# Graph attention with a mixture of experts: split probabilities in four places instead of eight

## The chip, the core and the metric

The kernel runs on one core of a Trainium2 chip. The metric is the device time of one execution in microseconds; before the change the median of three runs is 1801.49 (1799.87 to 1801.79). The engines named here: TensorE (PE in the rows) multiplies, VectorE (DVE) and ScalarE (ACT) work on elements, GpSimd (POOL) and SyncE (SP) issue most DMAs; ACT issues some too. Each engine takes its own instructions in order and waits for the others by semaphores.

## The reference

N = 4096 rows of D = 512; one attention layer masked by a graph, then a layer of 8 experts of which each row uses 2, each with a residual.

```python
q = _layernorm(x) @ Wq.T + bq;  k = key @ Wk.T + bk;  v = value @ Wv.T + bv
scores = einsum('nd,md->nm', q, k) / 4096 ** 0.5
adj_scores = scores * adj
adj_scores = where(abs(adj_scores) < 1e-05, -1e9, adj_scores)
x = x + (softmax(adj_scores) @ v) @ Wm.T + bm
...
gate = softmax(_layernorm(x) @ Wg + bg);  top_k(gate, 2), normalized
x = x + sum over the two experts of gate * (_layernorm(x) @ We[e].T + be[e])
```

## The kernel before

Products are near fp32: each operand is split into an fp16 half and the fp16 remainder, and a product is three fp16 matmuls (high-high, high-low, low-high). Keys and values are laid out once (8 groups of 512), with the weights folded in. Then 32 row tiles of 128 rows go through attention, and last come 78 blocks of 128 routed rows through the experts.

**A row tile t** has 8 chunks c of 512 columns (CW). Its steps: TensorE makes scores(t, c) in one of four banks; `times_adj` (L1173, VectorE) adds a row constant and multiplies with adj into one of two places `s_adj`; `absolute` (L865, ScalarE) writes |s| to `w`; `mask` (L1180, L1183, VectorE) puts -1e9 where it is tiny and takes the maximum; after chunk 7 `softmax_bias` (L1191) gives the bias. `exponent` (ScalarE) then makes two exponents of a chunk: L873 in fp32 into one of two places `prob`, with a row sum, and L878 in fp16 into `p_split[c]`. `low_half` (L1195, VectorE) writes fp32 less fp16 beside it. `turn_probs` (SP, L518) transposes `p_split[c]` by a DMA into one of four places `pT`, which is free when the value product of four chunks ago is done (`pv_mm`). `times_values` (L1670 to L1672, TensorE) multiplies pT with the values into one bank, over all chunks of the tile. `residual` (L1215, VectorE) divides by the sum and adds x; it counts `x1_done`, for which chunk 0 of the next tile's `times_values` waits, since the bank is one.

**The order is written out by hand** in a function `attend` for each engine, and the tiles are staggered: while TensorE makes scores(t, .), the exponents, halves and transposes are those of tile t-1 and the residual is that of t-2. TensorE's order in tile t is scores 0 and 1; value product 6 of t-2; scores 2; value product 7 of t-2; scores 3; value product 0 of t-1; scores 4; and so on in turn up to value product 5 of t-1. Beside this run the splitting of expert weights in pieces (tiles 2 to 17), the routing of rows (layer norm, gate, ranks, scatter into regions in DRAM called `slots`), and from tile 20 on the transposing of routed rows out of DRAM (L536). Before tile 20 and near the end SP fills the ends of the regions with pad rows (`pad_regions`, L584), from a constant in SBUF, `pad_row`.

SP's queue in tile t holds, in this order: transposes 0 and 1 of t-1, (from tile 20 on a block out of DRAM,) loads of adj for chunks 4 and 5 of t (each after `times_adj` of four chunks ago), transpose 2, load 6, transpose 3, the residual's transfers, load 7, transposes 4 to 7 with the loads of the next tile between them.

Of the kernel before, what the change touches and what calls it, by code (L numbers as in the profile page):

```python
# [5 lines left out]
F32 = mybir.dt.float32  # L6
F16 = mybir.dt.float16
# [5 lines left out]
P = 128  # L13
# [6 lines left out]
def graph_attention_moe_kernel(nc, x, adj, keyT, valueT, Wq, bq, Wk, bk, Wv, bv, WmT, bm, Wg, bg, WeT, be, outs):  # L20
# [45 lines left out]
    BEHIND = 3  # L66
    ADJ, PTR, SB, LAG = 4, 4, 4, 2
    GATE_STEPS, PICK_STEPS, SLOT_STEPS = 9, 2, 5
# [8 lines left out]
    PRIMED = 16  # L77
    SS = WS * float(N) ** 0.5
    assert D == 512 and GW == 512 and SS == 1024.0

# [3 lines left out]
    with ctx:  # L84
        def sb(name, shape, dt):
            return ctx.enter_context(nc.sbuf_tensor(name, shape, dt))
# [25 lines left out]
        def carve(words):  # L112
# [18 lines left out]
            "p (i h k n) -> p i h k n", i=2, h=2, k=KC)  # L131
        bk_wide, bv_wide = (b_wide[:, i] for i in range(2))


        taken[0] = 0
        w = carve(N)
        p_split = carve(N).bitcast(F16).rearrange("p (c h n) -> p c (h n)", c=C, h=2)
        adj_in = carve(ADJ * CW).rearrange("p (c n) -> p c n", c=ADJ)
        pT = carve(PTR * MT * P).bitcast(F16).rearrange("p (b f n) -> p b f n", b=PTR, f=2 * MT)
        s_adj = carve(2 * CW).rearrange("p (b n) -> p b n", b=2)  # L140
        prob = carve(2 * CW).rearrange("p (b n) -> p b n", b=2)
        q_in = carve(KC * P).bitcast(F16).rearrange("p (h k n) -> p h k n", h=2, k=KC)
# [27 lines left out]
        tokT = carve(YB * KC * P).bitcast(F16).rearrange("p (b h k n) -> p b h k n", b=YB, h=2, k=KC)  # L170
        y_tmp = carve(2 * D).rearrange("p (b d) -> p b d", b=2)
        assert taken[0] <= 12288
# [3 lines left out]
        adj_at = 2 * N  # L176
        tok_in = [work[:, at:at + ROW] for at in (adj_at, adj_at + ROW_AT, adj_at + 2 * ROW_AT, 12288)]
        tok_in += [moe_words[:, at:at + ROW] for at in range(RING * D, RING * D + (TOKS - YB) * ROW_AT, ROW_AT)]
        row_last = moe_words[:, RING * D + (TOKS - YB) * ROW_AT:RING * D + (TOKS - YB) * ROW_AT + ROW]
        assert len(tok_in) == TOKS and adj_at + 3 * ROW_AT <= adj_at + ADJ * CW <= 12288  # L180

# [44 lines left out]
        row_ids = sb("row_ids", [P, TH], F32)  # L226
        pad_row = sb("pad_row", [P, ROW], F32)
        region_start = sb("region_start", [P, E], F32)
# [219 lines left out]
        def _(sp):  # L448
# [35 lines left out]
            sp.wait_ge(r_done, G * GT)  # L484
            sp.dma_start(q_in, q_dram[0]).then_inc(q_loaded, 16)
            for c in range(ADJ):
                sp.dma_start(adj_in[:, c, :], adj_tiles[0, :, c * CW:(c + 1) * CW]).then_inc(adj_loaded[c], 16)
# [23 lines left out]
            def turn_probs(t, c):  # L511

                sp.wait_ge(p_lo, t * C + c + 1)
                settle()
                if not (is0(t) and c < PTR):
                    sp.wait_ge(pv_mm, t * C + c - PTR + 1)
                settle()
                sp.dma_start_transpose(pT[:, c % PTR, :, :], p_split[:, c, :]).then_inc(pT_loaded[c % PTR], 16)  # L518

# [59 lines left out]
            def pad_regions(h):  # L579

                sp.wait_ge(tables_done, h + 1)
                for e in range(E):
                    at = sp.value_load(pad_at[0:1, h, e:e + 1], min_val=0, max_val=(DUMMY - 1) * P)
                    sp.dma_start(slots[h][bass.ds(at, P), :], pad_row[:, :]).then_inc(padded[h], 16)  # L584

# [7 lines left out]
            attend_io(TH + 2, 1)  # L593
            attend_io(TH + 3, 1)
            pad_regions(0)
            attend_io(TH + 4, 1, turns=True)
# [26 lines left out]
            def load_bias(e):  # L623

                sp.wait_ge(exp_done, (T - 1) * C + e + 1)
                sp.wait_ge(p_hi, (T - 1) * C + e + 1)
# [3 lines left out]
            for b in range(RING):  # L630
                sp.wait_ge(y_added[b], PRIMED)
            sp.wait_ge(slotted, 32 * TH)
# [174 lines left out]
        def _(act):  # L807
# [20 lines left out]
            def project(g, last=False):  # L828
# [15 lines left out]
                for j in range(KC):  # L844
# [4 lines left out]
                    if j == 0 and not is0(g):  # L849
                        act.wait_ge(q_stored, g * 16)  # L850
                    nc.scalar.activation(q_out[:, :, 0, j, :], mm_bank(j).rearrange("p (t n) -> p t n", t=GT),
                                         ACT.Identity, bias=u_col[:, j:j + 1]).then_inc(proj_hi, 1)
# [8 lines left out]
            def absolute(t, c):  # L861
                act.wait_ge(s_read, t * C + c + 1)
                if not is0(t):
                    act.wait_ge(p_hi, t * C - C + c + 1)
                nc.scalar.activation(w[:, c * CW:(c + 1) * CW], s_adj[:, c % 2, :], ACT.Abs).then_inc(abs_done, 1)  # L865

            def exponent(t, c):

                if c == 0:
                    act.wait_ge(bias_done, t + 1)  # L870
                if not (is0(t) and c < 2):
                    act.wait_ge(p_lo, t * C + c - 1)
                nc.scalar.activation(prob[:, c % 2, :], w[:, c * CW:(c + 1) * CW], ACT.Exp,  # L873
                                     bias=exp_bias[:, :], scale=1.0 / SS,
                                     accum_out=sum_part[:, c:c + 1]).then_inc(exp_done, 1)
                if not is0(t):
                    act.wait_ge(pT_loaded[c % PTR], (t - 1) * 16 * (C // PTR) + 16 * (c // PTR + 1))
                nc.scalar.activation(p_split[:, c, 0:CW], w[:, c * CW:(c + 1) * CW], ACT.Exp,  # L878
                                     bias=exp_bias[:, :], scale=1.0 / SS).then_inc(p_hi, 1)

# [31 lines left out]
            def attend(t, routes, splits=False, stores=False):  # L912
# [13 lines left out]
                if last:  # L926
                    load_expert(1)
                for c in range(5, C):
                    exponent(t - 1, c)
                absolute(t, 2)  # L930
                if splits:
                    piece_high(t - 2, 0)
                absolute(t, 3)
                if last:
                    load_expert(2)
# [90 lines left out]
        def _(dve):  # L1026
# [165 lines left out]

            def low_half(t, c):
                dve.wait_ge(p_hi, t * C + c + 1)
                nc.vector.tensor_tensor(p_split[:, c, CW:2 * CW], prob[:, c % 2, :], p_split[:, c, 0:CW],  # L1195
                                        ALU.subtract).then_inc(p_lo, 1)
# [201 lines left out]
            def attend(t, h=None, counts=False, spreads=False):  # L1398
# [12 lines left out]
                mask(t, 1)  # L1411
                low_half(t - 1, 5)
                low_half(t - 1, 6)
                times_adj(t, 2)
                low_half(t - 1, 7)
                mask(t, 2)
# [399 lines left out]
```

## Time and profile before

| | us |
|---|---|
| median of the runs | 1801.49 |
| span of the profiled execution | 1802.0 |
| TensorE busy | 1767.0 (98%) |
| VectorE busy | 1173.9 (65%) |
| ScalarE busy | 724.2 (40%) |
| GpSimd busy | 253.8 (14%) |
| DMA, mean rate | 174 GB/s |

All durations below are those of the profiled execution. The chain of work that ended last is TensorE for 91% of the span. Matmuls are pipelined, one starts some 0.22 us after the one before, while its own row says 0.38; a wait is the gap that a row gives in brackets, with what ended it.

### The profile page before, as it was taken

What the parts mean: (1) busy time and instruction counts of PE and PEld (TensorE: products, weight loads), DVE (VectorE), ACT (ScalarE), POOL (GpSimd) and SP (SyncE); (2) the same over time, 40 slices, a digit from 0 to 9 for tenths busy, and PEclk for the clock granted to TensorE, in tenths of its full rate; (3) what the DMA queues carried; (4) which work ended last, traced back from release to release, by engine and by line L of the source; (5) the groups of instructions that cost most, each with busy time, mean ns of one, the idle gap of its engine ahead of it and who ended that gap; (6) DMA issues with size and microseconds to landing.
All of it is one profiled execution on the core that took longest, in us unless ns stands there. A gap on an engine that the chain in (4) does not pass through costs nothing.

```text
span 1802.0 us, 33037 instructions
## 1 busy us (share of the span) xinstructions
PE 1767.0 (98%) x8614; PEld 820.4 (46%) x8614; DVE 1173.9 (65%) x3161; ACT 724.2 (40%) x1406; POOL 253.8 (14%) x285
## 2 busy tenths in 40 slices
PE   8999999999999999999999999999999999899996
PEld 3444444444444444444444444444444444344553
DVE  6888766666666666666666766666666666363542
ACT  4444444444444434434444343333333344123432
POOL 2000000101000000000011000000000000145565
PEclk9999999999999999999999999999999999999998
DMA  6455456677777777667676687777777778999997
GB/s 211 164 187 187 158 133 149 152 169 167 165 163 167 167 163 167 158 162 166 155 164 145 166 192 179 182 170 173 171 178 177 169 182 256 213 230 256 192 165 100
DMA packets 479308, 313.95 MB, mean 174 GB/s; under 512 B 366481, under 2 KB 382865, under 8 KB 479250
## 3 DMA queue, kind: packets, MB, share of 16 engines
q1 hardware_dynamic: 441650, 249.76, 58.0%
q0 software_dynamic: 16864, 38.35, 10.8%
q10 hardware_dynamic: 20736, 25.18, 4.8%
q8 instruction: 22, 0.36, 0.1%
q14 instruction: 36, 0.29, 0.1%
HBM read 151.10 MB, written 76.37 MB: 126 GB/s over the span
## 4 chain that ended last, share of the span: by engine, by line
PE 91%; DMA 3%; issue 3%; DVE 1%; POOL 1%; ACT 1%; SPq 0%; POOLq 0%; DVEq 0%; ACTq 0%
PE ps L1557 18%; PE ps L1559 18%; PE ps L1558 18%; PE ps L1670 11%; PE ps L1671 11%; PE ps L1672 11%; DMA work<-work 1%; DMA out<-val_region,tok_ids 1%; PE ps L1744 1%; PE ps L1614 1%; DMA work<-q_scratch 0%; DMA turned_rows<-work 0%; DVE work L1173 0%; PE ps L1680 0%; POOL out L723 0%
## 5 line engine op out<-in xcount | busy, mean ns | idle before, releaser
L1557 PE MATMUL ps<-key_region,work 128*128 128x512 f16 (+1 forms) x1220 | 462.4, 379 | 0.5 <-DMA work<-q_scratch 0.5
L1558 PE MATMUL ps<-key_region,work 128*128 128x512 f16 (+1 forms) x1220 | 462.4, 379 | 0.0
L1559 PE MATMUL ps<-key_region,work 128*128 128x512 f16 (+1 forms) x1220 | 462.4, 379 | 0.0
L1670 PE MATMUL ps<-val_region,work 128*128 128x512 f16 x1024 | 388.6, 379 | 12.1 <-DMA work<-work 10.2
L865 ACT ACTIVATE work<-work 128x512 f32<-128x512 f32 x256 | 161.3, 630 | 567.0 <-DVE work L1173 566.5
L1671 PE MATMUL ps<-val_region,work 128*128 128x512 f16 x1024 | 388.7, 380 | 0.0
L1672 PE MATMUL ps<-val_region,work 128*128 128x512 f16 x1024 | 388.5, 379 | 0.0
L1173 DVE SCALAR_TENSOR_TENSOR work<-ps,r_cur,work 128x512 f32<-128x512 f32 x256 | 191.8, 749 | 151.2 <-PE ps L1559 137.2
L1195 DVE TENSOR_TENSOR work<-work 128x512 f16<-128x512 f32 x256 | 176.4, 690 | 75.9 <-ACT work L878 75.8
L873 ACT ACTIVATE work<-work,exp_bias 128x512 f32<-128x512 f32 x256 | 181.4, 709 | 72.0 <-DVE exp_bias L1191 55.4
L1183 DVE CUSTOM_DVE_ANT_0 work<-work 128x512 f32<-128x512 f32 x256 | 177.3, 693 | 49.5 <-DVE work L1180 47.7
L1559 PEld LDWEIGHTS ps<-key_region,work 128*128 128x128 f16 x1220 | 119.4, 98 | 144.0
L1557 PEld LDWEIGHTS ps<-key_region,work 128*128 128x128 f16 x1220 | 119.4, 98 | 142.5 <-issue 4.1
L1558 PEld LDWEIGHTS ps<-key_region,work 128*128 128x128 f16 x1220 | 119.4, 98 | 138.6
L878 ACT ACTIVATE work<-work,exp_bias 128x512 f16<-128x512 f32 x256 | 180.7, 706 | 2.2 <-DMA work<-work 2.2
L1180 DVE TENSOR_SCALAR work<-work 128x512 f32<-128x512 f32 x256 | 109.2, 426 | 108.7 <-ACT work L865 103.9
L1670 PEld LDWEIGHTS ps<-val_region,work 128*128 128x128 f16 x1024 | 100.0, 98 | 130.3 <-DMA work<-work 11.4
L1672 PEld LDWEIGHTS ps<-val_region,work 128*128 128x128 f16 x1024 | 100.2, 98 | 121.4 <-issue 0.8
L1671 PEld LDWEIGHTS ps<-val_region,work 128*128 128x128 f16 x1024 | 100.1, 98 | 112.0 <-issue 0.6
L750 POOL COPY work<-gate 128x1 f32<-128x1 f32 x62 | 19.7, 317 | 870.1 <-DVE slots_u L1304 762.5
L786 POOL DMA_INDIRECT out<-val_region,tok_ids x78 | 120.8, 1549 | 86.4 <-DMA out<-val_region,tok_ids 47.2
L1004 ACT ACTIVATE val_region<-work,tok_gates 128x512 f32<-128x512 f32 x78 | 56.3, 722 | 158.2 <-DVE work L1509 131.9
(208 smaller groups left out, 1673.7 us busy)
## 6 DMA issues: line engine op xcount, KB each, us to landing
work<-in_adj SPq DMA_DIRECT2D x256, 256.0 KB, 3.0
turned_rows<-work SPq DMA_DIRECT2D x33, 256.0 KB
work<-in_valueT SPq DMA_DIRECT2D x8, 1024.0 KB, 6.7
work<-in_x SPq DMA_DIRECT2D x8, 1024.0 KB, 5.3
work<-in_keyT SPq DMA_DIRECT2D x8, 1024.0 KB, 5.4
q_scratch<-work SPq DMA_DIRECT2D x8, 1024.0 KB, 5.1
work<-q_scratch SPq DMA_DIRECT2D x32, 256.0 KB, 2.8
work<-in_x SPq DMA_DIRECT2D x32, 256.0 KB, 3.1
```

The source lines that it names most:

```text
L865: nc.scalar.activation(w[:, c * CW:(c + 1) * CW], s_adj[:, c % 2, :], ACT.Abs).then_inc(abs_done, 1)
L873: nc.scalar.activation(prob[:, c % 2, :], w[:, c * CW:(c + 1) * CW], ACT.Exp, bias=exp_bias[:, :], scale=1.0 / SS, accum_out=sum_part[:, c ...
L878: nc.scalar.activation(p_split[:, c, 0:CW], w[:, c * CW:(c + 1) * CW], ACT.Exp, bias=exp_bias[:, :], scale=1.0 / SS).then_inc(p_hi, 1)
L1173: nc.vector.scalar_tensor_tensor(s_adj[:, c % 2, :], s_bank(c), r_cur[:, :], adj_in[:, c % ADJ, :], ALU.add, ALU.mult).then_inc(s_read, 1)
L1183: nc.vector.tensor_tensor_reduce(out=masked, in0=s_adj[:, c % 2, :], in1=masked, scale=1.0, scalar=-3.0e38, op0=ALU.add, op1=ALU.max, accu ...
L1195: nc.vector.tensor_tensor(p_split[:, c, CW:2 * CW], prob[:, c % 2, :], p_split[:, c, 0:CW], ALU.subtract).then_inc(p_lo, 1)
L1557: nc.tensor.matmul(bank, st[0], mv[0], start=(k == 0), stop=False)
L1558: nc.tensor.matmul(bank, st[0], mv[1], start=False, stop=False)
L1559: last = nc.tensor.matmul(bank, st[1], mv[0], start=False, stop=(k == n - 1))
L1670: nc.tensor.matmul(bank, st[0], mv[0], start=first, stop=False)
L1671: nc.tensor.matmul(bank, st[0], mv[1], start=False, stop=False)
L1672: last = nc.tensor.matmul(bank, st[1], mv[0], start=False, stop=final)
```

## The change

`p_split` has four places (PS) instead of eight. The two exponents change places: the fp16 one comes first, into place c % 4, and waits there until the transpose has emptied the place four chunks ago; the fp32 one writes over its scores in `w`, and `prob` is gone. `low_half` reads `w` and waits for both exponents; `absolute` of the next tile, which overwrites `w`, waits for `low_half`. Exponent 7 moves behind `absolute` 3, `times_adj` 2 moves ahead of `low_half` 6, and `low_half` 7 behind `mask` 3. `pad_row` lies in the region of `q_out` until ScalarE first writes there, and `pad_regions` copies the pads from the dummy rows of `slots`, DRAM to DRAM. Regions of the work buffer move; 14 KB of each partition are left unused. In the diff's core, places of other regions and asserts are left out:

```diff
-    ADJ, PTR, SB, LAG = 4, 4, 4, 2
+    ADJ, PTR, PS, SB, LAG = 4, 4, 4, 4, 2
...
+        pad_row = q_out.rearrange("p t h k n -> p (t h k n)").bitcast(F32)[:, 2 * KC * P:2 * KC * P + ROW]
...
-        p_split = carve(N).bitcast(F16).rearrange("p (c h n) -> p c (h n)", c=C, h=2)
+        p_split = carve(PS * CW).bitcast(F16).rearrange("p (c h n) -> p c (h n)", c=PS, h=2)
...
-        prob = carve(2 * CW).rearrange("p (b n) -> p b n", b=2)
...
-                sp.dma_start_transpose(pT[:, c % PTR, :, :], p_split[:, c, :]).then_inc(pT_loaded[c % PTR], 16)
+                sp.dma_start_transpose(pT[:, c % PTR, :, :], p_split[:, c % PS, :]).then_inc(pT_loaded[c % PTR], 16)
...
-                    sp.dma_start(slots[h][bass.ds(at, P), :], pad_row[:, :]).then_inc(padded[h], 16)
+                    sp.dma_start(slots[h][bass.ds(at, P), :], slots[h][DUMMY * P:(DUMMY + 1) * P, :]).then_inc(padded[h], 16)
...
+                    if j == 0 and is0(g):
+                        for b in range(RING):
+                            act.wait_ge(y_added[b], PRIMED)
...
-                    act.wait_ge(p_hi, t * C - C + c + 1)
+                    act.wait_ge(p_lo, t * C - C + c + 1)
...
-                if not (is0(t) and c < 2):
-                    act.wait_ge(p_lo, t * C + c - 1)
-                nc.scalar.activation(prob[:, c % 2, :], w[:, c * CW:(c + 1) * CW], ACT.Exp,
-                                     bias=exp_bias[:, :], scale=1.0 / SS,
+                if not (is0(t) and c < PS):
+                    act.wait_ge(pT_loaded[c % PTR], t * 16 * (C // PTR) + 16 * (c // PTR))
+                weights = w[:, c * CW:(c + 1) * CW]
+                nc.scalar.activation(p_split[:, c % PS, 0:CW], weights, ACT.Exp,
+                                     bias=exp_bias[:, :], scale=1.0 / SS).then_inc(p_hi, 1)
+                nc.scalar.activation(weights, weights, ACT.Exp, bias=exp_bias[:, :], scale=1.0 / SS,
                                      accum_out=sum_part[:, c:c + 1]).then_inc(exp_done, 1)
-                if not is0(t):
-                    act.wait_ge(pT_loaded[c % PTR], (t - 1) * 16 * (C // PTR) + 16 * (c // PTR + 1))
-                nc.scalar.activation(p_split[:, c, 0:CW], w[:, c * CW:(c + 1) * CW], ACT.Exp,
-                                     bias=exp_bias[:, :], scale=1.0 / SS).then_inc(p_hi, 1)
...
-                for c in range(5, C):
+                for c in range(5, C - 1):
                     exponent(t - 1, c)
                 absolute(t, 2)
...
                 absolute(t, 3)
+                exponent(t - 1, C - 1)
...
             def low_half(t, c):
+                dve.wait_ge(exp_done, t * C + c + 1)
                 dve.wait_ge(p_hi, t * C + c + 1)
-                nc.vector.tensor_tensor(p_split[:, c, CW:2 * CW], prob[:, c % 2, :], p_split[:, c, 0:CW],
+                nc.vector.tensor_tensor(p_split[:, c % PS, CW:2 * CW], w[:, c * CW:(c + 1) * CW], p_split[:, c % PS, 0:CW],
...
                 low_half(t - 1, 5)
+                times_adj(t, 2)
                 low_half(t - 1, 6)
-                times_adj(t, 2)
-                low_half(t - 1, 7)
                 mask(t, 2)
...
                 mask(t, 3)
+                low_half(t - 1, 7)
```

ScalarE in the loop over the tiles, before: the exponents 5, 6 and 7 of tile t-1 (L873 in fp32, L878 in fp16) and then absolute(t, 2) (L865).

```order
L873 ACTIVATE work,sum_part<-work,exp_bias 128x512 [waits p_lo]
L878 ACTIVATE work<-work,exp_bias 128x512 [waits pT_loaded1]
L872 REGISTER_ALU
L873 ACTIVATE work,sum_part<-work,exp_bias 128x512 [waits p_lo]
L878 ACTIVATE work<-work,exp_bias 128x512 [waits pT_loaded2]
L872 REGISTER_ALU
L873 ACTIVATE work,sum_part<-work,exp_bias 128x512 [waits p_lo]
L878 ACTIVATE work<-work,exp_bias 128x512 [waits pT_loaded3]
L862 REGISTER_ALU
L864 REGISTER_ALU [waits s_read]
L865 ACTIVATE work<-work 128x512 [waits p_hi]
```

The same place after (L881 in fp16, L883 in fp32, L872 absolute); what `pT_loaded` is waited for is now the transpose of the same tile, four chunks back.

```order
L881 ACTIVATE work<-work,exp_bias 128x512 [waits pT_loaded1]
L883 ACTIVATE work,sum_part<-work,exp_bias 128x512
L881 ACTIVATE work<-work,exp_bias 128x512 [waits pT_loaded2]
L883 ACTIVATE work,sum_part<-work,exp_bias 128x512
L869 REGISTER_ALU
L871 REGISTER_ALU [waits s_read]
L872 ACTIVATE work<-work 128x512 [waits p_lo]
```

Exponent 7 has left this place, and exponent 6 stands right ahead of absolute(t, 2), first in its pair the one that waits for pT_loaded2.

VectorE in the same loop, before: low_half 6 (L1195), times_adj(t, 2) (L1173), low_half 7, mask(t, 2) (L1180, L1183), residual (L1215).

```order
L1195 TENSOR_TENSOR work<-work 128x512 [waits p_hi]
L1171 REGISTER_ALU
L1173 SCALAR_TENSOR_TENSOR work<-ps,r_cur,work 128x512 [waits adj_loaded2,s_mm]
L1194 REGISTER_ALU
L1195 TENSOR_TENSOR work<-work 128x512 [waits p_hi]
L1180 TENSOR_SCALAR work<-work 128x512 [waits abs_done]
L1183 ISA work,max_part<-work 128x512 [waits mask_done]
L1183 ISA max_part 128x1
L1212 ISA [waits inv_done,xc_done]
L1214 REGISTER_ALU [waits pv_mm]
L1215 SCALAR_TENSOR_TENSOR work<-ps,inv_sum,work 128x512 [waits x1_stored]
```

And after, from times_adj(t, 2) (L1179) over low_half 6 (L1202) and mask(t, 2) (L1186, L1189) to the residual (L1222):

```order
L1179 SCALAR_TENSOR_TENSOR work<-ps,r_cur,work 128x512 [waits adj_loaded2,s_mm]
L1200 REGISTER_ALU
L1202 TENSOR_TENSOR work<-work 128x512 [waits p_hi,exp_done]
L1186 TENSOR_SCALAR work<-work 128x512 [waits abs_done]
L1189 ISA work,max_part<-work 128x512 [waits mask_done]
L1189 ISA max_part 128x1
L1219 ISA [waits inv_done,xc_done]
L1221 REGISTER_ALU [waits pv_mm]
L1222 SCALAR_TENSOR_TENSOR work<-ps,inv_sum,work 128x512 [waits x1_stored]
```

times_adj(t, 2) has moved ahead of low_half 6, low_half 7 is gone from here, and the residual still stands behind low_half 6 and mask(t, 2).

## Rows read from the trace of the kernel before

**Rows 1.** Windows: us, then busy time of PE, PEld, DVE, ACT, POOL, clock, DMA

```profile
250.00:940.00 690.00, 690.00 (x3340) 313.87 (x3338) 470.39 (x1294) 292.39 (x624) 54.16 (x76) 1.00 0.70 163
1067.00:1486.00 419.00, 418.47 (x2025) 190.02 (x2024) 271.73 (x756) 165.94 (x343) 37.37 (x50) 1.00 0.77 176
```

**Rows 2.** Timeline (start, us, instruction) and landing of transpose 2, tile 13

```profile
741.82 0.66 SPq L518 DMA_TRANSPOSE work<-work  x1
DMA to landing us min/median/max: 3.5/3.5/3.5
742.31 0.71 ACT L873 ACTIVATE work<-work,exp_bias 128x512 f32<-128x512 f32 x1
743.02 0.70 ACT L878 ACTIVATE work<-work,exp_bias 128x512 f16<-128x512 f32 x1
745.22 0.63 ACT L865 ACTIVATE work<-work 128x512 f32<-128x512 f32 x1 [0.18 <-DVE work L1173]
745.88 0.43 DVE L1180 TENSOR_SCALAR work<-work 128x512 f32<-128x512 f32 x1
747.12 0.75 DVE L1215 SCALAR_TENSOR_TENSOR work<-ps,inv_sum,work 128x512 f32<-128x512 f32 x1
748.01 0.38 PE L1670 MATMUL ps<-val_region,work 128*128 128x512 f16 x1
```

**Rows 3.** Timeline of TensorE, the value product's start in tile 20

```profile
1041.90 0.38 PE L1670 MATMUL ps<-val_region,work 128*128 128x512 f16 x1 [1.86 <-DVE work L1215]
```

**Rows 4.** The same starts and landings, tiles 3 and 17; landings of all 120

```profile
324.16 1.24 SPq L518 DMA_TRANSPOSE work<-work  x1
DMA to landing us min/median/max: 4.2/4.2/4.2
331.05 0.38 PE L1670 MATMUL ps<-val_region,work 128*128 128x512 f16 x1
...
908.01 1.24 SPq L518 DMA_TRANSPOSE work<-work  x1
DMA to landing us min/median/max: 4.6/4.6/4.6
914.80 0.38 PE L1670 MATMUL ps<-val_region,work 128*128 128x512 f16 x1
...
DMA to landing us min/median/max: 3.3/4.1/6.0
```

**Rows 5.** The same, tiles 21 and 30

```profile
1077.14 1.25 SPq L518 DMA_TRANSPOSE work<-work  x1
DMA to landing us min/median/max: 5.0/5.0/5.0
1083.58 0.38 PE L1670 MATMUL ps<-val_region,work 128*128 128x512 f16 x1
...
1453.75 1.26 SPq L518 DMA_TRANSPOSE work<-work  x1
DMA to landing us min/median/max: 5.7/5.7/5.7
1460.20 0.38 PE L1670 MATMUL ps<-val_region,work 128*128 128x512 f16 x1
```

**Rows 6.** Waits of VectorE: us in total, times, longest

```profile
DVE work L1173 <- PE ps L1559: 137.2, 90, 2.4
```

**Rows 7.** Timelines of Pool and ScalarE: last pad transfer, first write of q_out

```profile
11.40 0.50 POOL L725 DMA_DIRECT2D slots<-pad_row  x1
52.01 0.69 ACT L851 ACTIVATE work<-ps,uc 128x512 f16<-128x512 f32 x1 [0.19 <-PE ps L1559]
```

**Rows 8.** Timeline of SP: the pads of the first half

```profile
1022.03 8.61 SPq L584 DMA_DIRECT2D slots<-pad_row  x8
```

**Rows 9.** Timeline of TensorE near attention's end; windows, columns as in rows 1

```profile
1536.97 0.61 PE L1670 MATMUL ps<-val_region,work 128*128 128x512 f16 x1 [8.81 <-DMA work<-work]
1537.00:1540.30 3.30, 3.30 (x8) 1.16 (x9) 0.00 (x0) 0.67 (x1) 0.00 (x0) 0.50 1.09 221
```

More of the change, by code:

```diff
@@ L78, in graph_attention_moe_kernel @@
     SS = WS * float(N) ** 0.5
+    assert PS == PTR
     assert D == 512 and GW == 512 and SS == 1024.0
@@ L132, in graph_attention_moe_kernel @@
         bk_wide, bv_wide = (b_wide[:, i] for i in range(2))
+        pad_row = q_out.rearrange("p t h k n -> p (t h k n)").bitcast(F32)[:, 2 * KC * P:2 * KC * P + ROW]
+        assert 2 * KC * P + ROW <= KC * GW
         taken[0] = 0
         w = carve(N)
-        p_split = carve(N).bitcast(F16).rearrange("p (c h n) -> p c (h n)", c=C, h=2)
+        p_split = carve(PS * CW).bitcast(F16).rearrange("p (c h n) -> p c (h n)", c=PS, h=2)
+        adj_at = taken[0]
         adj_in = carve(ADJ * CW).rearrange("p (c n) -> p c n", c=ADJ)
+        pT_at = taken[0]
         pT = carve(PTR * MT * P).bitcast(F16).rearrange("p (b f n) -> p b f n", b=PTR, f=2 * MT)
+        s_adj_at = taken[0]
         s_adj = carve(2 * CW).rearrange("p (b n) -> p b n", b=2)
-        prob = carve(2 * CW).rearrange("p (b n) -> p b n", b=2)
+        carve(KC * GW * 7 - taken[0])
         q_in = carve(KC * P).bitcast(F16).rearrange("p (h k n) -> p h k n", h=2, k=KC)
@@ L170, in graph_attention_moe_kernel @@
         tokT = carve(YB * KC * P).bitcast(F16).rearrange("p (b h k n) -> p b h k n", b=YB, h=2, k=KC)
-        y_tmp = carve(2 * D).rearrange("p (b d) -> p b d", b=2)
-        assert taken[0] <= 12288
+        assert taken[0] == adj_at
+        y_tmp = work[:, pT_at:pT_at + 2 * D].rearrange("p (b d) -> p b d", b=2)
         moe_words = val_region[:, :].bitcast(F32)
         y_out = moe_words[:, 0:RING * D].rearrange("p (b d) -> p b d", b=RING)
-        adj_at = 2 * N
-        tok_in = [work[:, at:at + ROW] for at in (adj_at, adj_at + ROW_AT, adj_at + 2 * ROW_AT, 12288)]
+        tok_in = [work[:, at:at + ROW] for at in (adj_at, adj_at + ROW_AT, adj_at + 2 * ROW_AT, s_adj_at)]
         tok_in += [moe_words[:, at:at + ROW] for at in range(RING * D, RING * D + (TOKS - YB) * ROW_AT, ROW_AT)]
         row_last = moe_words[:, RING * D + (TOKS - YB) * ROW_AT:RING * D + (TOKS - YB) * ROW_AT + ROW]
-        assert len(tok_in) == TOKS and adj_at + 3 * ROW_AT <= adj_at + ADJ * CW <= 12288
+        assert len(tok_in) == TOKS and 3 * ROW_AT <= ADJ * CW and ROW <= 2 * CW and 2 * D <= PTR * MT * P
         ident = sb("ident", [P, P], F32)
@@ L226, in graph_attention_moe_kernel @@
         row_ids = sb("row_ids", [P, TH], F32)
-        pad_row = sb("pad_row", [P, ROW], F32)
         region_start = sb("region_start", [P, E], F32)
@@ L485, in _ @@
             sp.dma_start(q_in, q_dram[0]).then_inc(q_loaded, 16)
+            sp.wait_ge(val_lo, G)
             for c in range(ADJ):
@@ L594, in _ @@
             attend_io(TH + 3, 1)
+            for b in range(RING):
+                sp.wait_ge(y_added[b], PRIMED)
             pad_regions(0)
@@ L623, in load_bias @@
             def load_bias(e):
-                sp.wait_ge(exp_done, (T - 1) * C + e + 1)
-                sp.wait_ge(p_hi, (T - 1) * C + e + 1)
+                sp.wait_ge(p_lo, (T - 1) * C + e + 1)
                 sp.dma_start(be_all[:, e, :], be[e:e + 1, :].to_broadcast([P, D])).then_inc(we_loaded[e], 16)
             sp.wait_ge(padded[0], 16 * E)
-            for b in range(RING):
-                sp.wait_ge(y_added[b], PRIMED)
             sp.wait_ge(slotted, 32 * TH)
@@ L850, in project @@
                         act.wait_ge(q_stored, g * 16)
+                    if j == 0 and is0(g):
+                        for b in range(RING):
+                            act.wait_ge(y_added[b], PRIMED)
                     nc.scalar.activation(q_out[:, :, 0, j, :], mm_bank(j).rearrange("p (t n) -> p t n", t=GT),
```

## The prediction

> **What bounds the kernel now.** I read the busy time by stretches first. TensorE is busy for the whole 690 us of the row tiles that also split expert weights, and for 418.47 of 419 us of the later ones [rows 1]: nothing can be gained there, and whatever makes TensorE wait is paid in full. So the question is which of its waits has the least slack. In a row tile t TensorE multiplies scores(t, 0..3) between the last two value products of tile t-2, and then starts times_values(t-1, 0), which overwrites the one output bank and so waits for x1_done, the residual of tile t-2 on VectorE. In the tile I follow, the residual starts at 747.12 and takes 0.75, so it ends at 747.87; TensorE starts that product at 748.01 [rows 2]. The slack is 0.14 us. That it binds is to be seen in the one tile where VectorE was late for another reason: TensorE stood idle 1.86 us for that line [rows 3]. On VectorE the residual stands behind mask(t, 2), which needs absolute(t, 2) from ScalarE, which stands behind the exponents of tile t-1. The rows to read next are therefore ScalarE's, and what they will wait for now: the DMA transposes on SP's queue.
>
> **The change part by part.** Exponent c of a tile writes its fp16 half into place c % 4. For c of 4 to 7 it must wait until the transpose of chunk c-4 of the same tile has landed; before, its place was emptied a tile ago. Chunk 6 decides. In the tile followed, its first exponent started at 742.31; transpose 2 was issued at 741.82 and landed 3.5 later, at 745.32 [rows 2]. SP can't issue it earlier: in its queue stand two transposes and two loads of adj ahead of it, the last of which waits for VectorE to read scores(t, 1).
>
> From the landing the chain is, link by link, of rows of the same tile [rows 2]: the two exponents 0.71 + 0.70 = 1.41; absolute(t, 2) to the start of the mask 0.66 (745.22 to 745.88); the mask's two instructions 1.24 (745.88 to 747.12); the residual 0.75. Sum 4.06, and 0.2 for the two hand-overs (landing to ScalarE, VectorE to TensorE; an estimate from the 0.03 between absolute's end and the mask, and the 0.14 above): 4.3. The second half of the split, low_half 6, lies beside absolute and its step to the mask. So the value product can start at 745.32 + 4.3 = 749.62 in place of 748.01: 1.6 us late.
>
> The same sum for the other tiles, issue + landing + 4.3 less the start of the product: tile 3 gives 324.16 + 4.2 + 4.3 - 331.05 = 1.6, tile 17 gives 908.01 + 4.6 + 4.3 - 914.80 = 2.1 [rows 4]; the 15 tiles 3 to 17 have 1.1 to 2.1, mean 1.73. From tile 20 on a transpose out of DRAM stands ahead in SP's queue and the landing is later: tile 21 gives 1077.14 + 5.0 + 4.3 - 1083.58 = 2.9, tile 30 gives 1453.75 + 5.7 + 4.3 - 1460.20 = 3.6 [rows 5]; the ten tiles 21 to 30 have 1.6 to 3.6, mean 2.83. Taking tile 2 with the first kind and 18 to 20 with the second: 16 x 1.73 = 27.7 and 13 x 2.83 = 36.8.
>
> Each tile pays it anew. After the stall TensorE sets the pace again: VectorE waits 137 us in all for scores before times_adj [rows 6], so its delay of some 2 us is gone two chunks later, and the next tile's exponents, which hang on its last chunks, keep their distance to TensorE. Nor does the stall of one tile hide that of the next, since everything between the start of the exponents and the residual shifts with them.
>
> Next to this the other edits are small. Behind the waiting exponent 6 on ScalarE stand absolute(t, 2), a weight piece and absolute(t, 3); behind low_half 6 on VectorE the mask, the residual, the routing and times_adj(t, 3). All of that is late by the same 2 us and has TensorE's stall as its cover: the score bank that times_adj(t, 3) frees is wanted only for scores(t, 7). Exponent 7, put behind absolute(t, 3), and times_adj(t, 2), put ahead of low_half 6, lie in that cover too: 0. Exponents 4 and 5 wait for transposes 0 and 1, issued well ahead; a few tenths on ScalarE, ahead of an absolute that waits for VectorE anyhow: 0. The new wait of low_half for the second exponent comes when the old one came, since either way it is the end of the pair: 0. The pad rows in q_out: ScalarE's first write there was at 52.01, Pool's last pad transfer was issued at 11.40 [rows 7]: 0, with 40 us of cover. Pads copied from DRAM: SP's eight issues took 8.61 us [rows 8] and stay; no row shows such a copy's landing, so -1 to +5 us once, taken as 0 since the sources are as large as before. At the end of attention the exponents of the last tile wait for the late transpose for which TensorE itself stood 8.81 us [rows 9], and the routing that hangs on them may hold TensorE up for 0 to 2: taken as 0.5.
>
> Sum: 1802.0 + 27.7 + 36.8 + 0.5 = 1867.0. The median of the runs is 0.5 below the profiled span, so 1866.5, **1866**.
>
> **The price of a transpose** is the term to doubt. The rows have 3.3 to 6.0 us, median 4.1, over the 120 transposes of the first kind of tile [rows 4]. The Trainium skill, page DMA: Bandwidth & Descriptors, section Anatomy of one DMA, counts about 2 us fixed and the bytes at 436 GB/s, an estimate of 2.6 us for 256 KB. No transpose in these rows was that quick.
>
> **Rivals.** *No stall.* It needs a landing within 748.01 - 4.3 - 741.82 = 1.9 us in the tile followed, and 1083.58 - 4.3 - 1077.14 = 2.1 in a later one [rows 2, 5]; against it speaks that the quickest in the rows is 3.3. The kernel then keeps 1801 to 1804. This is the case on the other side, and 1.9 us is the point from which it decides.
>
> *A landing halfway,* 2.6 us between 1.9 and the quickest 3.3, because a TensorE that stalls thins the traffic in which the transposes land: 741.82 + 2.6 + 4.3 - 748.01 = 0.7 and 1077.14 + 2.6 + 4.3 - 1083.58 = 0.5 a tile, 16 x 0.7 + 13 x 0.5 = 18, 1819. The page named above would have it so.
>
> *The least and the most in every tile:* 1.1 and 1.6 us give 16 x 1.1 + 13 x 1.6 = 38, 1840; 2.1 and 3.6 give 34 + 47 = 81, 1882. These are the ends of my own forecast.
>
> *The clock falls.* After the idle of 8.81 us eight matmuls ran at a granted clock of 0.50, which is 1.2 of 2.4 GHz, for 3.30 us, so 1.65 us were lost; after 1.86 us the next matmul had its 0.38 as always [rows 3, 9]. Stalls of 2.8 lie between, nearer to the harmless row. If each of the 13 late tiles paid 1.65 more, it would be 1866 + 21 = 1887.
>
> *The change doesn't do what it says,* in that the order would keep exponent 6 from the residual's path. The lists of the engines show it there, behind pT_loaded2 on ScalarE and through low_half and mask on VectorE; I give this no chance beyond that of no stall.
>
> **How the numbers follow.** Forecast 0.80; no stall 0.07, the landing halfway 0.03, clock 0.07; 0.03 for something faster that I don't see. Slower by over 0.2% (3.6 us, about what runs of this kernel can tell from no change): 0.80 + 0.03 + 0.07 = 0.90; same 0.07; faster 0.03. The range takes the forecast's own ends and the clock's case, 1840 to 1888.
>
> **What would show it.** In the changed kernel's profile: TensorE idle ahead of the first value product of nearly every tile, by VectorE's residual line, some 1.7 us, later 2.8 us, about 29 times; ScalarE idle ahead of the fp16 exponent by a DMA work<-work. A step is wrong if that first wait goes to the transpose but TensorE has no idle (slack misread), if the idle is there without ScalarE's DMA wait (another cause), or if granted clocks fall in the tiles. The forecast as a whole is wrong if transposes land in 2 us.

## The result and the profile after

The changed kernel takes 1849.46 us (median of 4 runs, 1847.5 to 1856.43) beside 1801.36 for the kernel before (4 runs): a ratio of 1.0279, 95% interval 1.026 to 1.0298. It is slower, as forecast, by 48 us where 65 were forecast: 1866 was 16.5 us too much. The profiled execution took 1850.22 us. The first and the fourth part of its page:

```profile
span 1848.5 us, 33100 instructions
...
PE 1775.5 (96%) x8614; PEld 820.2 (44%) x8614; DVE 1172.8 (63%) x3161; ACT 728.4 (39%) x1406; POOL 244.9 (13%) x285
...
PE 45%; DMA 19%; DVE 15%; issue 10%; ACT 5%; SPq 4%; POOL 1%; DVEq 1%; POOLq 1%; ACTq 0%
```

The last line is the chain that ended last, by engine. TensorE is 45% of it now, where it was 91% in the page of before; DMA, VectorE and ScalarE have entered it. The waits (us in total, times, longest) name the two ends of the new path, and the third row answers to [rows 6]:

```profile
PE ps L1677 <- DVE work L1222: 40.9, 28, 9.0
PE ps L1694 <- DVE picked L1297: 12.2, 1, 12.2
...
ACT work L881 <- DMA work<-work: 123.0, 54, 8.4
DVE work L1179 <- PE ps L1566: 117.9, 85, 3.0
```

L1677 is the first value product of a tile, L1222 the residual, L881 the fp16 exponent, L1179 `times_adj`. ScalarE now waits 54 times for a transpose; TensorE waits 28 times for the residual, where [rows 3] had one such wait. Between tiles VectorE still waits 118 us for scores, so each tile does begin anew.

By stretches, columns as in [rows 1]: tiles 2 to 17, 18 to 20, and 21 to 30.

```profile
273.60:956.10 682.50, 669.43 (x3233) 303.24 (x3232) 453.77 (x1261) 286.06 (x607) 52.02 (x76) 1.00 0.67 159
956.30:1095.80 139.50, 127.64 (x607) 57.15 (x604) 87.83 (x266) 49.91 (x103) 9.99 (x15) 0.96 0.64 150
1096.00:1533.40 437.40, 420.89 (x2021) 189.29 (x2019) 271.37 (x750) 166.32 (x341) 31.37 (x51) 1.00 0.71 168
```

In the first, 13.1 us of TensorE are idle where [rows 1] had none; in the second 11.9; in the third 16.5, where [rows 1] had 0.5. From the first score product of a tile to that of another, the timelines before and after give

| tiles | before | after | more | forecast |
|---|---|---|---|---|
| 2 to 17 | 667.1 | 682.7 | 15.6 | 27.7 |
| 18 to 20 | 127.1 | 139.7 | 12.6 | 8.5 |
| 21 to 30 | 418.3 | 437.6 | 19.3 | 28.3 |
| the rest of the span | 589.5 | 588.5 | -1.0 | 0.5 |

Now the tile of [rows 2], 13 (start, us, instruction), after:

```profile
751.86 1.24 SPq L523 DMA_TRANSPOSE work<-work  x1
...
755.27 0.72 ACT L881 ACTIVATE work<-work,exp_bias 128x512 f16<-128x512 f32 x1 [2.24 <-DMA work<-work]
755.90 0.70 ACT L883 ACTIVATE work<-work,exp_bias 128x512 f32<-128x512 f32 x1
...
756.60 0.61 ACT L872 ACTIVATE work<-work 128x512 f32<-128x512 f32 x1
...
757.34 0.42 DVE L1186 TENSOR_SCALAR work<-work 128x512 f32<-128x512 f32 x1
...
758.57 0.75 DVE L1222 SCALAR_TENSOR_TENSOR work<-ps,inv_sum,work 128x512 f32<-128x512 f32 x1
...
759.46 0.38 PE L1677 MATMUL ps<-val_region,work 128*128 128x512 f16 x1 [0.64 <-DVE work L1222]
```

This is the predicted path, link by link: transpose 2 issued at 751.86 and landed 3.4 us later (3.5 in [rows 2]); exponent 6, its fp32 twin, absolute(t, 2), the mask, the residual, the value product. From ScalarE's start to TensorE's it is 759.46 - 755.27 = 4.19 us, where 4.3 was forecast. TensorE's idle reads 0.64, and the loss is 0.80: matmuls that follow each other start 0.22 apart though each is shown 0.38 long, so an idle in the rows is 0.16 shorter than what it costs. That is half of the 1.6 forecast for this tile, and hardly by the landing: without its stall the product would stand at 758.66, so the transpose was issued 6.80 ahead of it, where [rows 2] have 748.01 - 741.82 = 6.19. A second profile of the kernel before has 747.12 - 740.34 = 6.78 in the same tile:

```profile
740.34 1.32 SPq L518 DMA_TRANSPOSE work<-work  x1
...
747.12 0.38 PE L1670 MATMUL ps<-val_region,work 128*128 128x512 f16 x1
```

So the profile that the forecast read has a late issue in this tile; the account of the prediction below takes this up.

Tiles 3, 17, 21 and 30 of [rows 4, 5]: the product's row, and the landing of the transpose ahead of it.

```profile
DMA to landing us min/median/max: 4.3/4.3/4.3
332.67 0.38 PE L1677 MATMUL ps<-val_region,work 128*128 128x512 f16 x1 [1.52 <-DVE work L1222]
...
DMA to landing us min/median/max: 3.5/3.5/3.5
930.05 0.38 PE L1677 MATMUL ps<-val_region,work 128*128 128x512 f16 x1 [0.78 <-DVE work L1222]
...
DMA to landing us min/median/max: 3.7/3.7/3.7
1113.42 0.38 PE L1677 MATMUL ps<-val_region,work 128*128 128x512 f16 x1 [1.81 <-DVE work L1222]
...
DMA to landing us min/median/max: 5.1/5.1/5.1
1505.51 0.52 PE L1677 MATMUL ps<-val_region,work 128*128 128x512 f16 x1 [2.87 <-DVE work L1222]
```

In tile 3 the transpose took 4.3 (4.2 before), and the stall is the forecast one: 1.52 + 0.16 = 1.7 against 1.6. In tiles 17, 21 and 30 it landed 1.1, 1.2 and 0.6 sooner than before, and their stalls are smaller than the forecast by 1.2, 0.9 and 0.5. All transposes of tiles 3 to 17 have 3.5 as their median, where [rows 4] have 4.1:

```profile
DMA to landing us min/median/max: 3.0/3.5/4.3
```

Tile 20 is a case of its own. SP's queue there, and TensorE's first products after it:

```profile
1040.95 10.22 SPq L589 DMA_DIRECT2D slots<-slots  x8
1051.39 2.81 SPq L523 DMA_TRANSPOSE work<-work  x2
1055.49 1.25 SPq L541 DMA_TRANSPOSE work<-slots  x1
1056.87 0.97 SPq L514 DMA_DIRECT2D work<-in_adj  x2
1058.03 1.28 SPq L523 DMA_TRANSPOSE work<-work  x1
...
1067.47 0.58 PE L1677 MATMUL ps<-val_region,work 128*128 128x512 f16 x1 [9.03 <-DVE work L1222]
1067.85 0.63 PE L1678 MATMUL ps<-val_region,work 128*128 128x512 f16 x1
...
1067.40:1071.70 4.30, 4.23 (x11) 0.50 0.64 169
```

The eight pad issues (10.22 us now, 8.61 in [rows 8]) stand ahead of the tile's transposes. Before, nobody waited for those; now ScalarE does, at transposes 0, 1 and 2, and TensorE for 9.03 us. Then the granted clock is 0.50 (1.2 of 2.4 GHz): ten matmuls start 0.43 apart in place of 0.22, some 2 us more. The clock fell likewise after the idle of 2.87 in tile 30 (granted 0.54 and 0.59 over 4 us, some 1.6 us lost), and not after one of 2.73 in tile 18, whose next matmuls have their 0.38.

### The profile page after: what moved, and what is told of

It reads as the page before. It is cut to its first block, busy times and chain, and to the rows that moved or that the text cites. A ratio compares the mean times of both kernels' runs of the same rounds, so it can differ in the third digit from the quotient of the medians.

```text
span 1848.5 us, 33100 instructions
## 1 busy us (share of the span) xinstructions
PE 1775.5 (96%) x8614; PEld 820.2 (44%) x8614; DVE 1172.8 (63%) x3161; ACT 728.4 (39%) x1406; POOL 244.9 (13%) x285
## 4 chain that ended last, share of the span: by engine, by line
PE 45%; DMA 19%; DVE 15%; issue 10%; ACT 5%; SPq 4%; POOL 1%; DVEq 1%; POOLq 1%; ACTq 0%
DMA work<-work 10%; PE ps L1564 9%; PE ps L1566 9%; PE ps L1565 9%; DMA out<-val_region,tok_ids 8%; PE ps L1677 6%; PE ps L1678 5%; PE ps L1679 5%; DVE work L1179 3%; DVE work L1202 2%; ACT work L872 2%; DVE work L1186 2%; ACT work L883 2%; DVE work L1189 1%; SPq L523 1%
## 5 line engine op out<-in xcount | busy, mean ns | idle before, releaser
L1677 PE MATMUL ps<-val_region,work 128*128 128x512 f16 x1024 | 390.1, 381 | 41.5 <-DVE work L1222 40.9
L872 ACT ACTIVATE work<-work 128x512 f32<-128x512 f32 x256 | 160.7, 628 | 501.5 <-DVE work L1179 499.8
L1179 DVE SCALAR_TENSOR_TENSOR work<-ps,r_cur,work 128x512 f32<-128x512 f32 x256 | 191.8, 749 | 133.1 <-PE ps L1566 117.9
L1202 DVE TENSOR_TENSOR work<-work 128x512 f16<-128x512 f32 x256 | 176.3, 689 | 150.6 <-ACT work L883 150.4
L881 ACT ACTIVATE work<-work,exp_bias 128x512 f16<-128x512 f32 x256 | 182.3, 712 | 184.0 <-DMA work<-work 123.0
L1189 DVE CUSTOM_DVE_ANT_0 work<-work 128x512 f32<-128x512 f32 x256 | 177.2, 692 | 48.8 <-DVE work L1186 48.8
L883 ACT ACTIVATE work<-work,exp_bias 128x512 f32<-128x512 f32 x256 | 180.8, 706 | 0.0
L1186 DVE TENSOR_SCALAR work<-work 128x512 f32<-128x512 f32 x256 | 108.8, 425 | 104.8 <-ACT work L872 103.8
L1677 PEld LDWEIGHTS ps<-val_region,work 128*128 128x128 f16 x1024 | 100.3, 98 | 167.5 <-issue 57.5
L754 POOL COPY work<-gate 128x1 f32<-128x1 f32 x62 | 14.0, 225 | 845.8 <-DVE slots_u L1311 757.7
```

Source lines behind the costliest of these rows:

```text
L881: nc.scalar.activation(p_split[:, c % PS, 0:CW], weights, ACT.Exp, bias=exp_bias[:, :], scale=1.0 / SS).then_inc(p_hi, 1)
L883: nc.scalar.activation(weights, weights, ACT.Exp, bias=exp_bias[:, :], scale=1.0 / SS, accum_out=sum_part[:, c:c + 1]).then_inc(exp_done, 1)
L1179: nc.vector.scalar_tensor_tensor(s_adj[:, c % 2, :], s_bank(c), r_cur[:, :], adj_in[:, c % ADJ, :], ALU.add, ALU.mult).then_inc(s_read, 1)
L1189: nc.vector.tensor_tensor_reduce(out=masked, in0=s_adj[:, c % 2, :], in1=masked, scale=1.0, scalar=-3.0e38, op0=ALU.add, op1=ALU.max, accu ...
L1202: nc.vector.tensor_tensor(p_split[:, c % PS, CW:2 * CW], w[:, c * CW:(c + 1) * CW], p_split[:, c % PS, 0:CW], ALU.subtract).then_inc(p_lo, 1)
L1677: nc.tensor.matmul(bank, st[0], mv[0], start=first, stop=False)
```

## The experiments

**The place or the wait.** Two kernels have eight places again (four more in the memory that the change left unused), with everything else as changed. One waits for the transpose of the tile before, as the kernel before did; the other keeps the changed kernel's wait, though no place needs it.

```diff
+        p_more = carve(PS * CW).bitcast(F16).rearrange("p (c h n) -> p c (h n)", c=PS, h=2)
+        place = lambda c: p_split[:, c] if c < PS else p_more[:, c - PS]
...
-                if not (is0(t) and c < PS):
-                    act.wait_ge(pT_loaded[c % PTR], t * 16 * (C // PTR) + 16 * (c // PTR))
+                if not is0(t):
+                    act.wait_ge(pT_loaded[c % PTR], (t - 1) * 16 * (C // PTR) + 16 * (c // PTR + 1))
```

> The changed kernel with eight places again (four more in the unused space), so exponent c waits for the transpose of the tile before, as it did before the change; order, fp32 exponents over the scores and pads from DRAM stay. Theory (the wait for the same tile's transpose makes the residual late): TensorE's idle ahead of the first value product falls from 41 us to under 10, most of it in tile 20; 1800 to 1812 us. Rival (the new order on VectorE and ScalarE, or the exponents written in place, do it): 1849 us, idle as in the changed kernel.

> Eight places as in the kernel with eight places, but the exponents keep the changed kernel's wait for the transpose of the same tile four chunks back; this wait is the one difference between the two. Theory: 1849 us within 6, TensorE idle ahead of the first value product about 41 us. Rival (the four places themselves, by where they lie, and not the wait): as with eight places, 1800 to 1812 us.

Measured: 1797.8 us, ratio 0.9986 (0.9977 to 0.9996), and with the wait 1851.16, ratio 1.0287 (1.0272 to 1.0303). TensorE's waits for the residual, of the first and of the second:

```profile
PE ps L1679 <- DVE work L1224: 0.6, 1, 0.6
```

```profile
PE ps L1679 <- DVE work L1224: 38.6, 28, 8.4
```

So it is the wait on the same tile's transpose, and it alone: the new order, the fp32 probabilities over the scores and the pads out of DRAM together cost nothing while it is away. The first came out below the 1800 to 1812 that I expected, as tile 20 hardly stalled either. At 0.14% below the kernel before it is the lowest time measured here, at the price of 8 KB of the memory saved.

**The chain at the other end: who stands behind exponent 6.** The residual goes ahead of low_half 6, so that it no longer hangs on exponent 6; in a second kernel it goes only half as far, between low_half 6 and mask(t, 2).

```diff
 # residual first
                 times_adj(t, 2)
+                if h is not None:
+                    residual(t - 2)
                 low_half(t - 1, 6)
                 mask(t, 2)
                 if h is not None:
-                    residual(t - 2)
...
 # residual earlier
                 low_half(t - 1, 6)
+                if h is not None:
+                    residual(t - 2)
                 mask(t, 2)
                 if h is not None:
-                    residual(t - 2)
```

> The changed kernel, with one edit: VectorE's residual(t-2) stands ahead of low_half 6 and mask(t, 2) in place of behind them. Four places and the wait for the transpose stay. Theory: the idle of TensorE goes although ScalarE still waits for the transposes (123 us in all), since x1_done no longer hangs on exponent 6: 1800 to 1815 us, ScalarE's DMA wait within 20 us of 123. Rival (scores or transposes late for the value product itself): 1849 us.

> The changed kernel with residual(t-2) put between low_half(t, 6) and mask(t, 2), so that only the mask leaves the chain. Theory (landing, two exponents, low_half or absolute and mask, residual, first value product): the chain is shorter by the mask's two instructions, 1.24 us, and has low_half's end in their place; the 1.0 us stall of tiles 2 to 17 falls to 0 to 0.2 and the 1.6 of the later ones to 0.3 to 0.5, so 1806 to 1815 with tile 20's stall of 9 down to about 8. Rival (the time goes into general lateness of VectorE and not into this chain): 1840 to 1850 as the changed kernel. ScalarE's wait for transposes stays at some 120 us by both.

Measured: 1807.68, ratio 1.0053 (1.0034 to 1.0073), and 1816.6, ratio 1.009 (1.007 to 1.0109). Waits of the first, then of the second:

```profile
ACT work L881 <- DMA work<-work: 117.0, 53, 7.4
PE ps L1678 <- DVE work L1222: 2.3, 1, 2.3
```

```profile
ACT work L881 <- DMA work<-work: 120.4, 54, 7.5
PE ps L1678 <- DVE work L1222: 12.8, 12, 7.3
```

ScalarE waits about as long as in the changed kernel (123.0), while TensorE waits for the residual once, or a third as long. So 42 of the 48 us went through the residual; the 117 us that ScalarE still waits leave the first kernel 0.5% above the kernel before. With the mask's 1.24 us out of the chain, the stalls of tiles 2 to 17 (some 0.8 of idle each) are gone but for one of 0.28, and those of tiles 21 to 30 are 0.8 or less; 1.75 in tile 18 and 7.27 in tile 20 remain. The second kernel came 1.6 us above the top of its range, 1806 to 1815.

**The chain's start: the issue.** SP's transpose of chunk 2 stands behind a load of adj which waits for VectorE. Ahead of it, it needs only its own place.

```diff
                 adjacency(t, 4)
-                adjacency(t, 5)
                 turn_probs(t - 1, 2)
+                adjacency(t, 5)
```

> The changed kernel with SP's transpose of chunk 2 put ahead of its second load of adj, which waits for VectorE; the transpose then waits for the value product that empties its place, done some 0.6 to 0.7 us before its present issue. Theory (issue + landing + chain sets TensorE's start): each tile's stall is 0.65 us shorter, 1.0 to 0.35 in tiles 2 to 17 and 1.6 to 0.95 in 18 to 30, so 29 x 0.65 = 19 us less than the changed kernel: 1826 to 1836. Rival (the landing grows by what the issue gains, as transposes share the queue's engines, or the stall hangs on something else): 1845 to 1850.

Measured: 1821.02, ratio 1.0112 (1.0092 to 1.0132): 28 us below the changed kernel, where 19 were expected. In tile 13 the issue moved from 8.74 us behind the tile's first score product to 8.03 (744.02 - 735.99):

```profile
744.02 1.29 SPq L523 DMA_TRANSPOSE work<-work  x1
...
747.30 0.72 ACT L881 ACTIVATE work<-work,exp_bias 128x512 f16<-128x512 f32 x1 [1.41 <-DMA work<-work]
...
751.53 0.38 PE L1677 MATMUL ps<-val_region,work 128*128 128x512 f16 x1
...
PE ps L1677 <- DVE work L1222: 17.9, 14, 7.7
```

With the chain's 4.19 us the value product could start at 747.30 + 4.19 = 751.49, and TensorE reaches it at 751.53: no idle. Tiles 4 to 17 have next to none, and tiles 21 to 30 have 0.3 to 1.2 in place of 0.9 to 2.9; tiles 2 and 3 have 1.4 and 1.0, and tile 20 the 7.7. The landing did not grow by what the issue gained (3.3 here, 3.4 in the changed kernel), as the rival had it. It shrank, which the expectation had not reckoned with: the transposes of chunk 2 took 3.3 on average in tiles 4 to 17 in place of 3.6, and 3.7 in tiles 21 to 30 in place of 3.9. With the issue 0.7 sooner that makes 1.0 a tile in place of 0.65, and tile 30 no longer loses clock.

**The pads.** The changed kernel with the pads copied from `pad_row` in SBUF again; and the same with the residual first; and that with the sooner transpose as well.

```diff
-                    sp.dma_start(slots[h][bass.ds(at, P), :], slots[h][DUMMY * P:(DUMMY + 1) * P, :]).then_inc(padded[h], 16)
+                    sp.dma_start(slots[h][bass.ds(at, P), :], pad_row[:, :]).then_inc(padded[h], 16)
```

> The changed kernel with the pad rows in their own constant in SBUF and copied from there, as before the change. Theory (the copies from DRAM hold up the transposes of tile 20, whose stall was 9.0 us where 2.8 was forecast): the stall of tile 20 falls to 4 to 6 us and the time by 3 to 6 us, to 1843 to 1846. Rival (tile 20 is late only by the exponents' wait): 9 us and 1849 as before.

> The changed kernel with residual(t-2) ahead of low_half(t, 6) and the pad rows copied from SBUF as before. If the 6 to 8 us that the residual-first version is still above the kernel before come from the pads out of DRAM in tile 20 (TensorE's 3.5 us wait for q_scratch there among them): 1800 to 1804 and that wait under 1 us. If they come from elsewhere (routing behind the late exponents at the end): 1805 to 1809.

> Four places, residual(t-2) ahead of low_half(t, 6), the transpose of chunk 2 ahead of the second load of adj, pad rows copied from SBUF: the cures together. Theory (each acts on the same chain, and the residual is off it already): the tiles gain nothing more, but exponent 6 and the routing behind it come 0.6 us sooner and tile 20's wait for q_scratch shrinks: 1800 to 1805, against 1805.1 without the sooner transpose. Rival (adj's load, now behind the transpose, comes late for times_adj(t, 5)): 1806 to 1815, with VectorE's wait for adj in the rows.

Measured: 1847.21, ratio 1.0262 (1.0246 to 1.0277), some 2 us below the changed kernel and not clear of the scatter; then 1805.08, ratio 1.003 (1.0017 to 1.0043); and 1804.21, ratio 1.002 (1.0008 to 1.0032), the last two not clear of each other. In the first the issues and the longest stall, tile 20's, are

```profile
1040.22 8.72 SPq L588 DMA_DIRECT2D slots<-pad_row  x8
...
PE ps L1676 <- DVE work L1221: 38.6, 28, 6.8
```

So of the 9.0 us in tile 20 some 2.2 go with the copy out of DRAM, and 6.8 are there with either source, where I had expected 4 to 6. I put them down to the eight issues that stand ahead of transposes which are now waited for; the sum from the rows of before bears that out (below), but no run took the pads away from there. The second kernel came out as its second branch had it, 1805 to 1809: TensorE's wait for q_scratch in tile 21, which the first branch put down to the DRAM pads, stays at 3.2 us with pads from SBUF. With four places, then, the best version tried is 0.2% above the kernel before. Its waits show what is left (near the end the kernel before has the 8.81 of [rows 9] in place of the first):

```profile
PE ps L1694 <- DVE picked L1296: 10.2, 1, 10.2
...
PE ps L1564 <- DMA work<-q_scratch: 3.8, 3, 2.9
PE ps L1677 <- DVE work L1221: 0.3, 1, 0.3
```

**Why the transposes land sooner.** That is the largest term which the forecast had wrong. Five kernels: the kernel before, profiled anew; the kernel before with its buffers where the changed kernel has them; with the changed order of chunks alone; with the fp16 exponent ahead of the fp32 one alone; and, from above, eight places without the wait. The short diffs of the third and the fourth:

```diff
 # order alone
-                for c in range(5, C):
+                for c in range(5, C - 1):
                     exponent(t - 1, c)
...
                 absolute(t, 3)
+                exponent(t - 1, C - 1)
...
 # fp16 first
+                nc.scalar.activation(p_split[:, c, 0:CW], w[:, c * CW:(c + 1) * CW], ACT.Exp,
+                                     bias=exp_bias[:, :], scale=1.0 / SS).then_inc(p_hi, 1)
                 if not (is0(t) and c < 2):
                     act.wait_ge(p_lo, t * C + c - 1)
                 nc.scalar.activation(prob[:, c % 2, :], w[:, c * CW:(c + 1) * CW], ACT.Exp,
...
-                nc.scalar.activation(p_split[:, c, 0:CW], w[:, c * CW:(c + 1) * CW], ACT.Exp,
-                                     bias=exp_bias[:, :], scale=1.0 / SS).then_inc(p_hi, 1)
```

> The kernel before, unchanged, for a second profile. The question is why transposes land in 3.5 us (median of the row tiles) in the changed kernel and in every variant of it, against 4.1 and 3.9 us in the one profile of the kernel before. If that profile's chip or execution was the cause: medians here of 3.4 to 3.7 us. If the places of the buffers in SBUF are the cause: 3.9 to 4.2 us again. Time 1798 to 1803 either way.

> The kernel before with its buffers alone moved to where the changed kernel has them (eight places for split probabilities, the fp32 probabilities in their own buffer, waits, order and pads all as before). If the places decide how soon a transpose lands: 3.4 to 3.7 us here, with 3.9 to 4.2 in the kernel before of the same call. If not: the same median in both. Time by either theory within 0.2% of before, 1798 to 1803, since nobody waits for these transposes in it.

> The kernel before with the order of the changed one alone: exponent 7 behind absolute(t, 3) on ScalarE, times_adj(t, 2) ahead of low_half 6 and low_half 7 behind mask(t, 3) on VectorE; eight places, two places of fp32 probabilities, waits and pads as before. If the order is why transposes land in 3.5 us (median) and not 4.0: 3.4 to 3.6 here. If it is the exponents' own order (fp16 ahead of fp32) or the fp32 probabilities written over the scores: 3.9 to 4.1. Time 1795 to 1804 by both, since no place is waited for.

> The kernel before with one edit: of a chunk's two exponents the fp16 one is written ahead of the fp32 one, so that a transposed chunk is complete by VectorE's half alone, as in the changed kernel; eight places, two places of fp32 probabilities and the order of chunks stay. If this is why transposes land in 3.5 us in the row tiles and not in 4.0: 3.4 to 3.6 here. If it is that the fp32 probabilities are written over their scores: 3.9 to 4.1. Time 1795 to 1804 by both.

| kernel | us, ratio | landing, tiles 3 to 17 (min/median/max) | tiles 21 to 30 |
|---|---|---|---|
| before, anew | 1798.74, one run | 3.2/4.0/5.4 | 3.2/3.8/5.7 |
| before, buffers moved | 1799.7, 0.9994 (0.9983 to 1.0005) | 3.2/4.1/5.6 | 3.2/3.8/5.7 |
| before, order alone | 1799.69, 0.9992 (0.998 to 1.0004) | 3.0/3.9/6.0 | 3.2/3.5/5.6 |
| before, fp16 first | 1801.61, one run | 3.3/4.1/5.8 | 3.2/3.8/5.6 |
| eight places, no wait | 1797.8, 0.9986 | 3.0/3.5/4.5 | 3.2/3.5/4.5 |
| changed | 1849.46, 1.0279 | 3.0/3.5/4.3 | 3.2/3.5/5.1 |

The forecast hangs on the transposes of chunk 2 alone. Their means, in tiles 3 to 17 and 21 to 30, are 3.9 and 5.1 in the kernel before; 4.1 to 4.3 and 4.9 to 5.3 in its second profile and in the three kernels with one edit; 3.6 and 3.9 with eight places and no wait, and in the changed kernel.

None of the three edits does it alone, nor is it the execution that was profiled. The stall is not the cause either, since the fifth kernel has none and the same 3.5, nor is the source of the pads, as with pads from SBUF the median is 3.5 too. Left are the fp32 probabilities written over their scores, with the waits that go with it, or several edits together; neither was tried alone, so this stays open.

## Why the prediction was right, and where its size was off

**What bounds the kernel** held. TensorE has no slack to speak of at the first value product of a tile (0.14 us in [rows 2]), and a residual that is late is paid in full.

**The path** held in each link: the same-tile wait at exponent 6, absolute(t, 2), the mask, the residual. Each end of it was cut apart from the other (residual first, transpose sooner), and 42 and 28 of the 48 us came back. The chain was 4.19 us against the forecast 4.3, in tiles 3, 13, 17, 20, 21 and 30 alike. That each tile pays anew held too. Tiles 2 and 19 show no idle, but their product stands 4.20 and 4.19 behind exponent 6 as well (285.10 to 289.30, 1012.40 to 1016.59), some 0.26 later than without a stall.

**The landing, and the issue it is counted from,** are what was mis-sized. The prediction took both from one profile of before, tile by tile. In the changed kernel tiles 2 to 17 lost 15.6 us for 27.7, tiles 21 to 30 lost 19.3 for 28.3: 21 us too many in all.

In tiles 21 to 30 it is the landing (5.0 in tile 21 and 5.7 in 30, then 3.7 and 5.1; on average 5.1 and then 3.9). That took 12 us off, an issue 0.24 closer to the product gave 2.4 back, the shorter chain took 0.9 off, and the clock in tile 30 gave some 1.6 back.

In tiles 3 to 17 the landing explains less than half. It came 0.31 sooner on average, 4.7 us in all (tile 17: 922.31 + 3.5 + 4.3 - 929.12 = 1.0, where 929.12 is the product without a stall; 0.94 was lost). Another 4.5 us are the issue. In tiles 6, 7, 9, 11, 13, 15 and 16 the profile of before has it only 6.2 ahead of the product; the changed kernel has 6.8 there, and so have the second profile of the kernel before and the three kernels with one edit. It thus belongs to the execution that was read, and the tile followed, 13, is one of the seven; what held the issue up stays open. In the second profile the landings are longer in turn, 4.07 on average in place of 3.94, and the sum from it is 4.07 + 4.3 - 6.78 = 1.6 a tile in place of 1.73. So two profiles of one kernel share the excess out differently between issue and landing; firm is that chunk 2 lands 0.5 to 0.6 sooner, against the product, in the changed kernel. The shorter chain gives 1.3 us. Tile 2 lost 0.25 and was given the average, 1.73, though its own rows make it 281.86 + 3.6 + 4.3 - 289.36 = 0.4.

I had named the landing as the term to doubt, and its direction was that of the rival "a landing halfway"; but its 2.6 us never occurred (the quickest in those tiles has 3.0), and its reason, thinner traffic behind a stalled TensorE, is not it: without stalls the landing is 3.5 as well. The issue had not been doubted at all.

**Pads taken as 0, and exponents 4 and 5 "issued well ahead"**, failed in tile 20. I counted the source of the pads and passed over that their 8.61 us of issue stand ahead of the transposes on SP's queue, which the same change turns from idle work into work that is waited for. The rows of before had it already: transpose 2 of tile 20 was issued late,

```profile
1037.46 1.26 SPq L518 DMA_TRANSPOSE work<-work  x1
```

and landed 4.6 us later, so that the prediction's own sum gives 1037.46 + 4.6 + 4.3 - 1041.90 = 4.5 beyond the 1.86 of [rows 3]. Giving tiles 18 to 20 the average of the later ones, 2.83, hid that. With pads from SBUF tile 20 stalled 6.83 - 1.86 = 5.0 longer than before, and with pads out of DRAM 7.2 longer, plus some 2 for the clock. Tiles 18 to 20 cost 12.6 for 8.5.

**The clock** was given 0.07 as a case in which all 13 late stalls cost 1.65 more. It fell in two tiles of them, for some 2 and 1.6 us.

**The tail** was forecast at 0.5 more and is 0.7 less: TensorE waits 12.2 us for the ranks (`picked`) there, in place of the 8.81 for a transpose of [rows 9]; the wait changed its name and the end hardly its time. With 0.3 less up to tile 2 the account closes: 1867.0 - 12.1 - 9.0 + 4.1 - 1.5 = 1848.5, the span. The two misses that matter had opposite signs: the landing with its issue made the forecast too large, the pads too small. That they offset each other in part was luck; the time lies in the lower part of the range, 1840 to 1888.

## What to carry to other kernels

Halving a ring of buffers cost nothing in itself here; it turned a wait on the last round into a wait on this one, and the price was landing plus chain less slack, at the first consumer that has no slack. Look for who stands behind the new waiter on its engine without needing it: here one line moved (the residual) gave back 42 of 48 us, and one transfer moved in the queue 28. Once a transfer is waited for, everything ahead of it in its queue counts, also what stands there only once; so work the sum out for the odd tile too, and read issues and landings from more than one profile.

## What the runs showed of the hardware

- In tiles 3 to 17 a DMA transpose of 256 KB within SBUF took 3.0 to 6.0 us from issue to landing, and its median shifted from 4.1 to 3.5 with the edits of this change, of which three, made alone, gave 3.9 to 4.1. A landing read before a change need not hold behind it.
- The Trainium skill, page DMA: Bandwidth & Descriptors, section Anatomy of one DMA, fits some 2.0 us and the bytes at 436 GB/s to transfers that GpSimd issues. The prediction's estimate of 2.6 us took this over to transposes that SP issues; in the row tiles of these runs none took less than 3.0, and the measurement decides.
- The copy of the pads out of DRAM took 10.22 us for eight issues, against 8.72 out of SBUF, counted on SP's queue alone.
- In the changed kernel TensorE's clock stayed at full after an idle of 2.73 us, and was at about half for some 4 us after 2.87 and 9.03. The length of the idle does not settle it: with pads from SBUF it stayed at full after 2.86 (tile 21), and with eight places and the wait it fell after 2.12 (tile 24, granted 0.69 over the next 3 us).
